# A graph kernel on one core: when VectorE starts on the next group's words, and one tile later for the list sort

**Profiler page.** How to read it: one execution, slowest core, us unless ns; L and a number is a source line. 1 busy time by engine, 2 the same in 40 slices (tenths; PEclk the granted TensorE clock), 3 DMA queues, 4 the chain that set the end, 5 groups by cost and what they waited for, 6 DMA issues and landing times. The chain is left out here.

```text
span 1772.4 us, 33379 instructions
## 1 busy us (share of the span) xinstructions
PE 1385.3 (78%) x12040; PEld 815.4 (46%) x12048; DVE 1115.8 (63%) x3588; ACT 705.7 (40%) x1254; POOL 973.9 (55%) x992
## 2 busy tenths in 40 slices
PE   4766775675965967948399899996995999999962
PEld 2444563554654645636255454443552444444431
DVE  3476777878878888887876745542434844353235
ACT  5989788496584865867300000001210000000026
POOL 1017757477476674775747725764760874675002
PEclk9887787787986978979699999997997999999985
DMA  8989999799797996997512201113441111111014
GB/s 345 417 351 404 394 409 397 292 395 379 284 398 270 391 385 264 405 348 319 192 30 79 62 16 44 49 52 82 121 105 32 44 47 43 41 49 43 1 52 138
DMA packets 102969, 362.02 MB, mean 204 GB/s; under 512 B 35104, under 2 KB 68640, under 8 KB 86432
## 3 DMA queue, kind: packets, MB, share of 16 engines
q1 hardware_dynamic: 62080, 287.85, 41.5%
q0 software_dynamic: 31264, 65.86, 12.6%
q10 hardware_dynamic: 9472, 6.29, 1.1%
HBM read 342.88 MB, written 17.04 MB: 203 GB/s over the span
## 5 line engine op out<-in xcount | busy, mean ns | idle before, releaser
L795 POOL DMA_INDIRECT sb_gathered<-in_x,sb_lists x584 | 602.6, 1032 | 407.0 <-issue 352.5
L731 ACT ACTIVATE sb_deg_junk<-sb_adj_rows,sb_deg_bias 128x1024 fp8e4<-128x1024 int32 x512 | 581.2, 1137 | 44.7 <-DMA sb_adj_rows<-in_adj 31.5
L222 PE MATMUL ps_bank<-sb_adj_rows,sb_feat_hi 128*128 128x512 fp8e4 x1392 | 417.8, 382 | 31.4 <-DVE sb_adj_rows L184 18.4
L222 PE MATMUL ps_bank<-sb_adj_rows,sb_feat_lo 128*128 128x512 fp8e4 x1392 | 416.9, 381 | 0.0
L555 PE MATMUL ps_bank<-sb_adj_rows,sb_row_pack 128*128 128x342 fp8e4 (+1 forms) x1536 | 295.3, 348 | 75.4 <-DMA sb_adj_rows<-in_adj 50.8
L184 DVE TENSOR_SCALAR sb_adj_rows<-sb_adj_t_bits 128x512 uint16<-128x512 uint16 x696 | 163.4, 304 | 217.8 <-PE ps_bank L222 211.1
L555 PEld LDWEIGHTS ps_bank<-sb_adj_rows,sb_row_pack 128*128 128x128 bf16 x1536 | 155.1, 106 | 172.3 <-issue 78.3
L222 PEld LDWEIGHTS ps_bank<-sb_adj_rows,sb_feat_hi 128*128 128x128 f16 x1392 | 136.0, 98 | 194.1 <-issue 22.1
L222 PEld LDWEIGHTS ps_bank<-sb_adj_rows,sb_feat_lo 128*128 128x128 f16 x1392 | 137.1, 98 | 166.9 <-issue 4.7
L331 POOL DMA_INDIRECT sb_gathered<-layer_out,sb_sum_work x146 | 150.4, 1030 | 96.2 <-issue 90.3
L331 POOL DMA_INDIRECT sb_gathered<-hidden_product,sb_sum_work x146 | 158.8, 1088 | 58.4 <-issue 43.3
(11 more groups left out here) (207 smaller groups left out, 1453.4 us busy)
## 6 DMA issues: line engine op xcount, KB each, us to landing
sb_adj_rows<-in_adj SPq DMA_DIRECT2D x128, 2048.0 KB
sb_gathered<-in_x,sb_lists POOLq DMA_INDIRECT x584, 7.7
sb_x1c<-layer_out SPq DMA_DIRECT2D x32, 256.0 KB, 2.9
layer_out<-sb_m_nat ACTq DMA_DIRECT2D x8, 512.0 KB, 13.1
out<-sb_hid POOLq DMA_DIRECT2D x16, 256.0 KB, 2.7
sb_gathered<-layer_out,sb_sum_work POOLq DMA_INDIRECT x146, 2.6
sb_gathered<-hidden_product,sb_sum_work POOLq DMA_INDIRECT x146, 2.6
sb_feat_hi<-in_x SPq DMA_DIRECT2D x8, 256.0 KB, 16.3
```

Source lines behind the costliest of these rows:

```text
L222: last = nc.tensor.matmul(bank[banks[g]][:, :], feat[:, u * ST + k, :], open_bits[n % OB][:, k, BPB * g:BPB * (g + 1), :].bitcast(fp8).rea ...
L731: a(nc.scalar.activation(deg_junk[c % 2][:, :], adj_rows[t % 2][:, c * DP:(c + 1) * DP], ACT.Square, bias=deg_bias[:, :], accum_out=deg_pa ...
L795: pool.indirect_dma_start(gathered[0:rows, G_AT[s] + n, :], None, x, bass.IndirectOffsetOnAxis(ap=lists[par][0:rows, s, k:k + 1], axis=0), ...
```

**Old kernel.**

- time, median of 3 runs: 1770.4 us (1768.53 to 1772.24)
- the profiled execution: 1773.98 us, its span 1772.4 us
- PE busy: 1385.3 us (78%)
- DVE busy: 1115.8 us (63%)
- ACT busy: 705.7 us (40%)
- POOL busy: 973.9 us (55%)
- gathers of x on POOL: 584 issues, mean 1032 ns

**Task.**

```python
# layer 0: maximum over the neighbours (0 where a row has none)
masked = where(adj[rows] != 0, x, lowest);  m = max(masked, axis=neighbours)
x = layernorm(x + m)
# layer 1: two dense layers over sums of neighbours
def layer(h, w_self, w_neigh):
    return relu(h @ w_self.T + (adj @ h) @ w_neigh.T)
x = layernorm(x + layer(layer(x, w_self_0, w_neigh_0), w_self_1, w_neigh_1))
```

**Change tried.**

`ranks` and the first three `hots` of group u move from the end of group u to tile 0 of group u + 1, behind `extract(u + 1, 0)`, and the steps that follow on DVE (`hots` of the rest, `keep_ranks`, `keep_lists`) each move one tile later. On PE, `spread_ranks` and `sort_lists` move one tile later too. Group 0 and the last group are left as they were.

```diff
@@ PE, group(u, sort, late, reduced)
                             if t == 1:
                                 count(sort)
-                            if t == (1 if sort is first else 2):
+                            if t == (1 if sort is first else 3):
                                 spread_ranks(sort, 0)
                                 sort_lists(sort)
-                            if t == (1 if sort is first else 3):
+                            if t == (1 if sort is first else 4):
                                 spread_ranks(sort, 1)
@@ DVE
+                def rank_started(u):
+                    ranks(u)
+                    hots(u, 0, HOTS)
+
                 def sort_started(u):
                     classes(u)
                     neighbours(u)
-                    ranks(u)
-                    hots(u, 0, HOTS)
+                    if u in (0, NG - 1):
+                        rank_started(u)
@@ DVE, for u in range(NG): for t in range(ST): ... extract(u, t)
                         if u >= 2:
                             if t == 0:
+                                rank_started(u - 1)
+                            if t == 1:
                                 hots(u - 1, HOTS, ST)
                                 keep_ranks(u - 1, 0)
-                            if t == 1:
+                            if t == 2:
                                 keep_lists(u - 1)
-                            if t == 2:
+                            if t == 3:
                                 keep_ranks(u - 1, 1)
                             if t <= 3:
                                 reduce_max(u - 2, 4 + t)
```

**After the run.** Change in run time: +2.2%.

The change makes the kernel slower: 1808.22 us (median of 4 runs, 1805.78 to 1812.06) against 1769.75 us (4 runs, 1768.53 to 1772.24), a ratio of 1.0218 with a 95% interval of 1.0196 to 1.0239, or 38.5 us more. The profiled executions have spans of 1810.4 and 1772.4 us.

What follows compares the result with a forecast made beforehand. VectorE was taken to set the pace in the first stage's middle groups. About 7 us more in each of five groups, 35 us, was cut to about 30 us: 1770 + 30 = 1800 us, range 1775 to 1816 us.

Steps and rivals of the forecast that it cites:

- VectorE sets the pace of the first stage: First stage, middle groups: VectorE is busy 95.86 us of a 116 us group, and TensorE's own stalls end on VectorE's work.
- The lists come a tile later, and the first reduction keeps its distance behind them: First stage: gathers start only after the later sorted lists, and the first reduction stays 31.7 us behind the lists.
- There was no slack: Ahead of the first reduction: VectorE already waits there in six groups, 26.3 us in all, so the delay cannot hide.
- The lists move by 10.1 us: In one first-stage group: the sorted lists' copy moves from 465.78 us to the place of the copy at 475.90 us.
- The next group's first words win about 3 us a group: At the group's end: words taken some 4 us sooner remove most of VectorE's 3.0 us wait for TensorE's sort.
- 7 us in each of five groups, 35 us, and rather less: First stage: lists about 7 us later cost 35 us over five groups, about 30 us as group 2 is limited otherwise.
- The way to the other side (1753 us): First stage: earlier landings put the first reduction under 31.7 us behind the lists, keeping 3 us in six groups; faster 0.14.

**Why the prediction was right.**

The direction and the mechanism held, and the size lay inside the range: 1800 us were forecast, 30 us more, and 1808.22 us were measured, 38.5 us more. The main cause is that the sorted lists come later, by 47.5 us over six groups, and that the reduction which needs the gathered rows stands a nearly fixed 32 us behind them: VectorE's wait ahead of it grew from 26.3 to 74.3 us. Three terms of the sum were off, and in part cancelled.

- **VectorE sets the pace of the first stage.** Right. The change left its busy time alone (1115.8 and 1116.7 us). In one group TensorE's stall ahead of its early products fell from 9.7 to 6.6 us, and its waits for VectorE at the group's two other meeting points grew from 19.4 to 29.5 us. With reductions, placings and moments a tile later, which is only another order, the kernel after had 49.4 us less of VectorE's waits for the first gathered rows and took 52.4 us less, and the kernel before had 39.4 us less of waits for gathered rows and took 37.4 us less.
- **The lists come a tile later, and the first reduction keeps its distance behind them.** Right. GpSimd needs 21 us to issue the 17 gathers, and the rows are there 8 us after the last starts; from lists to reduction it took 31.7 to 33.4 us before and 31.6 to 33.5 us after. Moving the lists alone a tile later, with the old order at the group's end, took 1814.78 us against 1771.54. With the whole change kept and the reductions, their placings and the moments moved a tile later as well, the wait fell to 24.9 us and the kernel took 1755.85 us.
- **There was no slack.** Right: VectorE already waited 3.2 to 6.1 us ahead of the first reduction in each of six groups, so nothing of the delay could hide there. Only 6.2 us came back behind it, from shorter waits for the later gathered rows. The kernel before with reductions, placings and moments a tile later, and so with slack, took 1734.16 us against 1771.54.
- **The lists move by 10.1 us.** Too much. The 10.1 us, from the copy of the lists to the place where it now happens, hold the copying itself, which moves along: it starts at 465.78 us, and the reduction that follows it in the kernel before at 467.89 us, 2.1 us later.

```profile
467.89 1.01 DVE L289 TENSOR_TENSOR sb_gathered<-sb_gathered 128x384 f32<-128x384 f32 x2
```

That leaves 8.0 us, and 8.0 to 8.8 us of VectorE's work did move ahead of the lists, 50.3 us in six groups.

- **The next group's words first win about 3 us a group.** Missed in most groups. VectorE waited some 3 us for TensorE's sort in three groups only. With this half of the change alone the kernel took 1762.02 us against 1771.54, and the lists came 2.7 to 3.1 us sooner in these three groups and at most 0.2 us sooner in the others. In the whole change two of the three waits went, the third shrank from 3.0 to 1.8 us, and two new ones of 1.8 and 2.9 us stood in the groups that sort lists 1 and 2. Over the stage these waits fell by 1.9 us, not by 3 us a group.
- **7 us in each of five groups, 35 us, and rather less.** The number of groups was wrong. Group 2, left out as "limited otherwise", grew by 8.0 us, and groups 3 to 7 by 9.6, 4.5, 5.7, 4.4 and 7.0 us: 39.2 us in six groups. The three groups in the middle, from which the 7 us were read, lost less than that. That 30 us came as near to 38.5 us was partly luck: the move of the lists, counted 2 us too long, made up for part of a win counted too often and of a group left out.
- **The way to the other side (1753 us)** asked for gathered rows to land sooner behind the lists. They didn't: 31.6 to 33.8 us stood in every kernel that I ran with the reductions at their old tile. It also counted 3 us won in six groups, where only three had such a wait.

The Trainium skill, "Perfetto Trace Analysis", section Optimization Strategy, advises to find the gaps on the engine whose performance one works on, within the regime, and to make what they depend on start sooner or complete faster. The trace agrees: the gap was 26.3 us over six groups, its dependency the sorted lists, and the change made it start later. In "DMA: Bandwidth & Descriptors", section Rules for kernel authors, the Trainium skill says to issue a DMA early, compute, and wait on its semaphore late. The runs agree: the kernel before with reductions, placings and moments a tile later, which waits later for the same gathers, won 37.4 us.

**What to carry to other kernels.**

When a step moves later, ask first what is started by its result and how far behind it the same engine comes back for that. If the engine already waits there, even for 3 us, nothing hides the move there, however good the reason for it; the work moved ahead of the release would have filled the wait behind it. And where two moves come in one change, price each alone and then both: here the first won 9.5 us, the second lost 43.2 us, and the two together lost 38.5 us and not 33.7.

**What the runs showed of the hardware.**

The time from lists to reduction was nearly constant, 31.6 to 33.8 us over four kernels and six groups each. GpSimd issued one gather every 1.30 us (1.00 us and 0.30 us ahead of it) before and after. A gather of x took a median of 7.7 us to land in the kernel before, where most of the 584 ran while the adjacency streamed in, and the gathers of fp32 rows of the same length in the later stages 2.6 us. These are the rows of the issues, with the median time to landing at the end:

```profile
sb_gathered<-in_x,sb_lists POOLq DMA_INDIRECT x584, 7.7
...
sb_gathered<-layer_out,sb_sum_work POOLq DMA_INDIRECT x146, 2.6
sb_gathered<-hidden_product,sb_sum_work POOLq DMA_INDIRECT x146, 2.6
```

I changed neither the number of gathers nor the load, so how much of the 7.7 us is due to the adjacency stream was not tested.
